# A vision tower with routed experts: a ring of four PSUM banks, result rows moved into the first layer, and a gate fed by the residual sum

### Which function is being tuned?

```python
def tower(x):
    h = patches(x) @ W.T + b                      # 1024 tokens of 256
    h = h + attention(layernorm(h))               # 16 heads, softmax(A1) - lamb * softmax(A2), then layernorm * gamma + beta
    h = h + experts(layernorm(h))
    return h

def experts(x):                                   # 8 experts, 2 per token, cap = 269 slots each
    probs = softmax(xf @ Wg)
    topv, topi = top_k(probs, 2)
    gates = topv / sum(topv)
    pos = place of the choice among those of its expert, in token order
    keep = pos < cap                              # the rest is dropped
    h = gelu(expert_in @ W1 + b1)                 # 269 x 256 @ 256 x 1024
    y = h @ W2 + b2                               # 269 x 1024 @ 1024 x 256
    return sum over the token's two choices of gates * keep * y
```

### Which lines change?

In the expert phase the first layer's tiles take turns in four banks (0, 1, 2, 7) in place of three. The transposed slots move from bank 7 to bank 6, which they share with the transposed result rows. PE transposes the results of the expert before ahead of the fifth tile of the first layer, and ACT copies them out behind the fifth gelu; the roundings of the next expert's first weights stand behind gelus 1, 3, 7 and 8 in place of 2, 4, 6 and 8.

In the pipeline the gate's transposes read the residual sum h, no longer the normalized row: the gate weights get their column means subtracted once ahead of the pipeline (a matmul with ones, two DVE operations), which takes off the row's mean, and 1/std enters as the scale of ACT's exp. The running count starts from e*269 in place of zero, its matmul stands first, and the destination is worked out with fewer steps (the maximum of the place and a trash row if over the limit). POOL sends a group's rows one tick later, behind the next group's rstd; the rounding of expert 0's first weights moves one tick forward, and their subtraction on POOL is done in two halves in ticks 6 and 7.

The declarations are left out here.

```diff
...
-        xt_whole = bank[7].rearrange("p (c s) -> p c s", c=DC)
+        ring = [bank[0], bank[1], bank[2], bank[7]]
+        xt_whole = bank[6].rearrange("p (c s) -> p c s", c=DC)
         xt_rest = bank[3][:, 0:DC * ST].rearrange("p (c s) -> p c s", c=DC)
...
                       allow_small_or_imprecise_dtypes=True).then_inc(made, 1)
+            pool.iota(prev[0:1, :], pattern=[[CAP, E]], base=0, channel_multiplier=0,
+                      allow_small_or_imprecise_dtypes=True).then_inc(made, 1)
             pool.affine_select(out=ident[:, :], in_=ident[:, :], compare_op=ALU.not_equal, fill=1.0, base=0,
...
                                pattern=[[-S, GI], [0, S]], channel_multiplier=1).then_inc(made, 1)
-            pool.wait_ge(made, 15)
+            pool.wait_ge(made, 16)
             pool.affine_select(out=same[:, :, :], in_=same[:, :, :], compare_op=ALU.is_ge, fill=0.0, base=S - 1,
...
-            def split_first(e):
-                for q in range(WQ):
+            def split_first(e, first, last):
+                for q in range(first, last):
                     pool.wait_ge(w1_rounded, e * WQ + q + 1)
...
                     power(ln2_var, ln2_rstd, var[:, 1:2], rstd[:, 1:2], d)
+                if d >= 1:
+                    send_rows(d - 1)
                 if 0 <= b < G:
...
                     power(lno_var, lno_rstd, var[:, 0:1], rstd[:, 0:1], c)
-                if d >= 0:
-                    send_rows(d)
                 if a + 2 < G:
                     embed_power(a + 2)
-                if a == G - 1:
-                    split_first(0)
+                if G - 2 <= a < G:
+                    split_first(0, 2 * (a - G + 2), 2 * (a - G + 3))
...
                 tick(t)
+            send_rows(G - 1)
...
                 if e + 1 < E:
-                    split_first(e + 1)
+                    split_first(e + 1, 0, WQ)
                 if e >= 1:
...
                     act.wait_ge(ld_ready, d + 1)
-                    act.activation(le[:, :], ld[:, :], ACT.Exp).then_inc(le_ready, 1)
+                    act.wait_ge(ln2_rstd, d + 1)
+                    act.activation(le[:, :], ld[:, :], ACT.Exp, scale=rstd[:, 1:2]).then_inc(le_ready, 1)
                 if 0 <= b < G:
...
                     columns_out(a + 1)
-                if a == G - 2:
+                if a == G - 3:
                     act.wait_ge(emb_done, G)
...
                     act.activation(w2_hi[:, e % 2, c], w2_sb[:, e % 2, c], ACT.Copy).then_inc(w2_rounded, 1)
-
-            def gelu(e):
-                for j in range(HC):
-                    h = bank[j % 3][:, 0:NS]
-                    act.wait_ge(l1_done, e * HC + j + 1)
-                    act.activation(h, h, ACT.Gelu_apprx_tanh, bias=b1_sb[:, e, j:j + 1]).then_inc(h_done, 1)
-                    if e + 1 < E and j % 2 == 1:
-                        round_first(e + 1, j // 2)
-
-            def slots_out(e):
-                act.wait_ge(xt_done, (e + 1) * 2)
-                if e >= 2:
-                    act.wait_ge(l1_done, (e - 1) * HC)
-                act.activation(x_hi[:, e % 2, :, 0:SP2 * P], xt_whole, ACT.Copy)
-                act.activation(x_hi[:, e % 2, :, SP2 * P:CAP], xt_rest, ACT.Copy).then_inc(x_rounded, 1)
...
+            def gelu(e):
+                for j in range(HC):
+                    h = ring[j % 4][:, 0:NS]
+                    act.wait_ge(l1_done, e * HC + j + 1)
+                    act.activation(h, h, ACT.Gelu_apprx_tanh, bias=b1_sb[:, e, j:j + 1]).then_inc(h_done, 1)
+                    if e + 1 < E and j in (0, 2, 6, 7):
+                        round_first(e + 1, (0, 2, 6, 7).index(j))
+                    if e >= 1 and j == 4:
+                        rows_out(e - 1)
+
+            def slots_out(e):
+                act.wait_ge(xt_done, (e + 1) * 2)
+                if e >= 2:
+                    act.wait_ge(l1_done, (e - 1) * HC)
+                act.activation(x_hi[:, e % 2, :, 0:SP2 * P], xt_whole, ACT.Copy)
+                act.activation(x_hi[:, e % 2, :, SP2 * P:CAP], xt_rest, ACT.Copy).then_inc(x_rounded, 1)
+
             act.wait_ge(small_in, 48)
...
                 gelu(e)
-                if e >= 1:
-                    rows_out(e - 1)
                 if e + 1 < E:
...
             dve.wait_ge(made, MADE)
+            dve.wait_ge(wg_sum, 1)
+            for c in range(DC):
+                ins = dve.scalar_tensor_tensor(out=wgc[:, c, :], in0=bank[7][:, D:D + E], scalar=-1.0 / D, in1=wg_sb[:, c, :],
+                                               op0=ALU.mult, op1=ALU.add)
+            ins.then_inc(wg_ready, 1)
...
                 dve.wait_ge(wo_read, g + 1)
-                then(dve.scalar_tensor_tensor(out=h_sb[:, g, :], in0=t1[:, :], scalar=rstd[:, 0:1], in1=h_sb[:, g, :],
-                                              op0=ALU.mult, op1=ALU.add))
+                dve.scalar_tensor_tensor(out=h_sb[:, g, :], in0=t1[:, :], scalar=rstd[:, 0:1], in1=h_sb[:, g, :],
+                                         op0=ALU.mult, op1=ALU.add).then_inc(hn_ready, 1)
+                dve.wait_ge(hn_ready, g + 1)
                 then(dve.bn_stats(stat[:, 1, :], h_sb[:, g, :]))
...
                 dve.tensor_scalar(xrow[:, g % 2, 0:D], h_sb[:, g, :], mv[:, 1, 0:1], rstd[:, 1:2],
-                                  ALU.subtract, ALU.mult).then_inc(x2_ready, 1)
+                                  ALU.subtract, ALU.mult)
                 dve.tensor_copy(xrow[:, g % 2, D:D + 1], token[:, g:g + 1])
...
                 m = did(dve.tensor_tensor(gs[:, 0:1], top[:, 0:1], top[:, 1:2], ALU.add))
-                if g >= 1:
-                    dve.wait_ge(cum_done, g)
-                    settled(m)
-                    n = did(dve.tensor_tensor(prev[:, :], prev[:, :], sel[:, :], ALU.add))
                 settled(m)
...
                 settled(n)
+                if g >= 1:
+                    dve.wait_ge(prev_ready, g)
                 dve.tensor_tensor(sel[:, :], oh[:, 0, :], oh[:, 1, :], ALU.add).then_inc(sel_ready, 1)
+                then(dve.tensor_scalar(limit[:, :], topf[:, :], float(CAP), float(CAP), ALU.mult, ALU.add))
...
                 dve.wait_ge(cum_read, g + 1)
-                then(dve.reduce_sum(pos[:, :], junk[:, :, :], AX.X))
-                dve.tensor_scalar(keep[:, :], pos[:, :], float(CAP), None, ALU.is_lt)
-                then(dve.scalar_tensor_tensor(out=dest[:, :], in0=topf[:, :], scalar=float(CAP), in1=pos[:, :],
-                                              op0=ALU.mult, op1=ALU.add))
-
-                then(dve.tensor_tensor(dsc[:, :], dest[:, :], trash[:, g, :], ALU.subtract))
-                then(dve.tensor_tensor(dsc[:, :], dsc[:, :], keep[:, :], ALU.mult))
-                dve.tensor_tensor(send[:, g, :], dsc[:, :], trash[:, g, :], ALU.add).then_inc(send_ready, 1)
+                then(dve.reduce_sum(dest[:, :], junk[:, :, :], AX.X))
+                then(dve.tensor_tensor(over[:, :], dest[:, :], limit[:, :], ALU.is_ge))
+                then(dve.tensor_tensor(over[:, :], over[:, :], trash[:, g, :], ALU.mult))
+                dve.tensor_tensor(send[:, g, :], over[:, :], dest[:, :], ALU.max).then_inc(send_ready, 1)
+                dve.tensor_tensor(prev[:, :], prev[:, :], sel[:, :], ALU.add).then_inc(prev_ready, 1)
...
                         dve.wait_ge(l2_done, e * DC)
-                    h = bank[j % 3][:, 0:NS]
+                    h = ring[j % 4][:, 0:NS]
                     dve.tensor_copy(hid_hi[:, j, :], h).then_inc(h_rounded, 1)
...
             def gate_logits(g):
-                pe.wait_ge(x2_ready, g + 1)
+                pe.wait_ge(hn_ready, g + 1)
                 if g >= 1:
...
                 for c in range(DC):
-                    mm = pe.transpose(bank[7][:, c * P:(c + 1) * P], xrow[:, g % 2, c * P:(c + 1) * P], ident[:, :])
+                    mm = pe.transpose(bank[7][:, c * P:(c + 1) * P], h_sb[:, g, c * P:(c + 1) * P], ident[:, :])
                 mm.then_inc(x2t_done, 1)
...
                 pe.wait_ge(x2t_ready, g + 1)
+                if g == 0:
+                    pe.wait_ge(wg_ready, 1)
                 for c in range(DC):
-                    mm = pe.matmul(bank[7][:, D:D + E], x2T[:, c, :], wg_sb[:, c, :], start=(c == 0), stop=(c == DC - 1))
+                    mm = pe.matmul(bank[7][:, D:D + E], x2T[:, c, :], wgc[:, c, :], start=(c == 0), stop=(c == DC - 1))
                 mm.then_inc(lg_done, 1)
...
+                pe.wait_ge(ld_ready, g + 1)
+                if g >= 1:
+                    pe.wait_ge(prev_ready, g)
+                pe.matmul(bank[7][:, D + E:D + 2 * E], ones[:, :], prev[:, :], start=True, stop=False)
                 pe.wait_ge(sel_ready, g + 1)
-                pe.matmul(bank[7][:, D + E:D + 2 * E], upper[:, :], sel[:, :], start=True, stop=False)
-                pe.matmul(bank[7][:, D + E:D + 2 * E], ones[:, :], prev[:, :], start=False, stop=True).then_inc(cum_done, 1)
```

(36 more changed lines are left out.)

### What does the profiler show before the change?

One profiled execution on the slowest core, in us unless ns is written; L12 is line 12 of the kernel. 1 busy time (PEld: TensorE's weight loads), 2 busy tenths in 40 slices (PEclk: granted clock), 3 DMA queues, 4 the chain that ended last, 5 costly groups with the idle time before them and its releaser, 6 DMA issues.

```text
span 300.4 us, 6118 instructions
## 1 busy us (share of the span) xinstructions
PE 243.4 (81%) x2272; PEld 221.2 (74%) x2272; DVE 188.9 (63%) x582; ACT 134.3 (45%) x308; POOL 134.3 (45%) x159
## 2 busy tenths in 40 slices
PE   0977897999999999548621199999999999999950
PEld 0766695899898989436411199998989898989940
DVE  4233454468686887555446168888787979797710
ACT  1020544254454587324105055657484848483410
POOL 6000413044445454764033033575757666666164
PEclk9999999799999999955765579999999999999995
DMA  7912293222434252501010654466747383303033
GB/s 201 351 47 78 41 329 91 71 58 89 116 119 147 93 179 73 195 0 38 18 53 19 204 205 151 169 196 159 214 141 220 135 247 111 37 2 37 2 37 37
DMA packets 14758, 35.38 MB, mean 118 GB/s; under 512 B 3397, under 2 KB 7434, under 8 KB 12682
## 3 DMA queue, kind: packets, MB, share of 16 engines
q1 hardware_dynamic: 11402, 30.66, 30.8%
q0 software_dynamic: 3328, 4.34, 8.3%
HBM read 25.00 MB, written 7.90 MB: 109 GB/s over the span
## 4 chain that ended last, share of the span: by engine, by line
PE 48%; DVE 17%; SPq 11%; DMA 8%; POOL 6%; issue 4%; ACT 3%; POOLq 1%; ACTq 0%; DVEq 0%
DVE hid_lo L766 7%; DVE hid_hi L764 6%; PE psum L816 6%; SPq L238 6%; PE psum L992 5%; PE psum L993 5%; PE psum L994 5%; PE psum L837 4%; PE psum L850 3%; PE psum L796 3%; DMA b_sb<-in_b 3%; PE psum L863 3%; PE psum L975 2%; POOL xbuf L372 2%; PE psum L873 2%
## 5 line engine op out<-in xcount | busy, mean ns | idle before, releaser
L334 POOL TENSOR_TENSOR w_lo<-w_sb,w_hi 128x512 fp32r<-128x512 f32 x32 | 41.0, 1284 | 38.4 <-ACT w_hi L414 38.4
L511 ACT ACTIVATE psum<-psum,b_sb 128x270 f32<-128x270 f32 x64 | 29.2, 457 | 43.4 <-PE psum L977 43.4
L390 POOL DMA_INDIRECT out<-yr,back x24 | 36.8, 1535 | 20.3 <-ACT yr L531 10.6
L975 PE MATMUL psum<-x_hi,w_hi 128*128 128x270 f32 x128 | 41.3, 323 | 1.6 <-issue 1.6
L992 PE MATMUL psum<-hid_hi,w_hi 128*128 128x270 f32 x128 | 37.7, 294 | 0.0
L976 PE MATMUL psum<-x_lo,w_hi 128*128 128x270 f32 x128 | 37.3, 292 | 0.0
L977 PE MATMUL psum<-x_hi,w_lo 128*128 128x270 f32 x128 | 37.3, 291 | 0.0
L994 PE MATMUL psum<-hid_hi,w_lo 128*128 128x270 f32 x128 | 36.8, 288 | 0.0
L993 PE MATMUL psum<-hid_lo,w_hi 128*128 128x270 f32 x128 | 36.8, 288 | 0.0
L325 POOL TENSOR_TENSOR rstd<-var,half 128x1 f32<-128x1 f32 x24 | 13.6, 567 | 46.9 <-DVE var L575 23.0
L764 DVE CAST hid_hi<-psum 128x270 fp32r<-128x270 f32 x64 | 27.9, 436 | 7.3 <-ACT psum L511 7.3
(11 more groups left out here) (135 smaller groups left out, 511.9 us busy)
## 6 DMA issues: line engine op xcount, KB each, us to landing
w_sb<-in_w SPq DMA_DIRECT2D x16, 1024.0 KB, 5.2
x_sb<-in_xh SPq DMA_DIRECT2D x8, 384.0 KB, 4.0
xbuf<-empty SPq DMA_DIRECT2D x8, 260.0 KB
xg<-xbuf SPq DMA_DIRECT2D x8, 260.0 KB
kblk<-kT SPq DMA_DIRECT2D x64, 32.0 KB, 2.0
out<-h_sb SPq DMA_DIRECT2D x8, 128.0 KB
wt_sb<-in_wt SPq DMA_DIRECT2D x1, 768.0 KB, 5.5
wk_sb<-in_wk SPq DMA_DIRECT2D x1, 512.0 KB, 7.8
```

Source lines behind the costliest of these rows:

```text
L334: pool.tensor_tensor(w1_lo[:, e % 2, c], w1_sb[:, e % 2, c], w1_hi[:, e % 2, c], ALU.subtract).then_inc(w1_split, 1)
L390: pool.indirect_dma_start(out=out[:, :], out_offset=bass.IndirectOffsetOnAxis(ap=back[0:n, e % 2, t:t + 1], axis=0), in_=yr[0:n, e % 2, t, ...
L511: act.activation(h, h, ACT.Gelu_apprx_tanh, bias=b1_sb[:, e, j:j + 1]).then_inc(h_done, 1)
L975: pe.matmul(h, w1_hi[:, r, k], x_hi[:, r, c, :], start=(c == 0), stop=False)
```

### How fast was the old version?

| | before |
|---|---|
| time, median of 3 runs | 302.23 us (301.57 to 304.88) |
| profiled execution | 302.4 us, span 300.4 us |
| busy over the span | PE 243.4, DVE 188.9, ACT 134.3, POOL 134.3 us |
| 131 to 149 us: busy PE, DVE; granted clock | 14.16, 10.19 of 18 us; 0.61 |
| 149 to 163 us: busy PE, DVE; granted clock | 3.20, 7.73 of 14 us; 0.60 |
| 232.0 to 246.6 us (one expert): busy PE, DVE, ACT, POOL; clock | 14.25, 12.24, 9.22, 9.77 of 14.6 us; 1.00 |
| first gelu of four experts in a row starts at | 217.81, 232.44, 247.06, 261.65 us |

### What was predicted before the run?

One dependent chain over four engines bounds the drain; in each expert DVE's splits limit the first layer and PE the second. 302.2 less 11 (drain) and 6 (experts) gives 285 us, range 280 to 291.

### Did it help?

New time over old: 0.950, so faster.

The changed kernel takes 287.34 us (median; 286.36 to 290.34) beside 302.8 us before; the ratio is 0.950, with a 95% interval of 0.941 to 0.959. The profiled execution took 287.1 us, its span is 285.0 us, 15.4 less than before.

The account below looks back on a forecast made before the run.

Parts of the forecast that it names:

- 11 in the drain: Token pipeline draining, about 120 to 163 us: shortening the dependent chain over PE, ACT, DVE and POOL saves 11 us.
- 6 in the experts: Expert phase: 0.8 us less per expert, seven and a bit times, saves 6 us.
- the two places: The draining token pipeline, bound by one dependent chain, and the expert phase at 14.6 us per expert.
- the waits that were to go: Group 5's rstd behind POOL, group 7's gate transposes after h_sb (3.2 us), PE's second layer behind DVE's splits.
- Freeing rstd from four subtractions: Group 5's rstd: two of four POOL subtractions move a tick earlier, rstd waits until about 124, not 129.8; 5.5 us.
- The tick between: Drain tick between group 5's rstd and the last group: pf's last ACT copies end at 142.4, so some 2 us return.
- The last group: Group 7's gate transposes start 3.2 us sooner from h_sb, and the count gets shorter; about 3.8 us.
- The experts: Expert period falls from 14.6 to about 13.8 us, 0.8 us each, with four banks and result transposes inside the first layer.
- ACT's row copies in mid-layer would push DVE into the period: First expert layer: copies (1.25 us) delay gelus five to eight; with DVE's 12.9 us of work, about 13.8 per expert.
- The way to slower: Expert phase: waiting row copies block gelus in ACT's queue, 2.5 us per expert, 20 in all, 311 us; slower 0.02.

### Why was the prediction right, and where it missed?

The forecast was 285 us (280 to 291), from 302.2 less 11 in the drain and 6 in the experts. Measured were 287.34 us, and by stages 9.2 in the drain and 6.2 behind it, which is 7.5 in the experts less 1.3 at the end. The direction, the two places and the waits that were to go held. One step failed: it left out what GpSimd's subtractions do to VectorE, and brought 2.1 us in place of 5.5. That the total is off by only 2.3 us is in part luck, since 1.3 us of TensorE's clock, which no step had counted, and 1.5 us more from the experts stood against it and against the loss at the end. Below, a tick runs from the first statistics of one group's output projection to those of the next; tick 10 ends with the last group's first send.

**The main cause.** The kernel became faster because two serial stretches got shorter. First, in the drain of the token pipeline, where a chain over four engines sets the time, ticks 8 to 10 take 31.7 us (14.32 + 8.19 + 9.18) in place of 42.5 (17.65 + 11.65 + 13.17), of which the tick ahead of them gives 1.24 back. Second, each expert takes 13.54 us in place of 14.60. With the expert phase alone put back to three banks and the old order, the kernel took 295.28 us and the period was 14.63, while the drain kept its gain but for 1.07 us in a tick where the output projection ran at half clock.

**Freeing rstd from four subtractions: 5.5 us forecast, 2.1 measured.** The step said that rstd (1/std of group 5's second normalization, in tick 8) would be ready at about 124 in place of 129.8 us, as POOL would do only two of expert 0's weight subtractions ahead of it. POOL was free as early as that, at 125.30 in a tick that starts 1.45 us later than before, but rstd ran at 126.93 because its input from DVE came late. The step left out what the subtractions do to DVE beside them. In the tick that took over the first two, and again in the next, two DVE operations on 128x2 elements with both inputs in SBUF took 1.23 and 1.20 us in place of 0.16: each stood until one subtraction of POOL (1.25 us) was over. That cost 1.24 us in tick 7 and left tick 8 with a gain of 3.33. With all four subtractions behind the last send the operations took 0.16 us everywhere, tick 7 took 11.81 us as before the change and tick 8 11.72, so the freed rstd and what comes with it are worth 5.9 us (17.65 less 11.72), of which 0.4 is TensorE's clock in the gate's matmuls; that kernel took 284.34 us. The gate's new source has no part in this: with the gate fed by the normalized row again, tick 8 took 13.81 us, no longer than in the changed kernel. With all four in tick 7, as before the change, four DVE operations stood 1.2 to 1.3 us each and tick 8 took 16.50. The kernel before escaped this by accident: the send ahead of the subtractions kept POOL waiting 1.18 us for DVE's last routing step, the subtractions began at 124.91, and DVE stood still from 124.83 to 130.39. Moving the send removed that barrier. This last point is read from the traces; no run put the send back alone.

**The tick between: 2 us forecast, 3.46 measured.** Its schedule gained about what was said: the attention values start 5.43 us after the tick does, in place of 7.57. With the gate fed by the normalized row again it was 6.07, so 0.6 of the 2.1 us come from the gate's source. The rest is TensorE's clock: the attention values took 1.08 us in place of 1.94 and the output projection 1.13 in place of 1.60, together 1.33 us, at a granted clock of 0.79 over the tick in place of 0.67. What brought the clock back sooner stays open. With the expert phase put back, an edit that touches nothing here, the projection took 2.05 us and the tick 9.26, so not all of the gain can be counted on.

**The last group: 3.8 us forecast, 3.99 measured.** The gate's transposes start 3.2 us sooner after h_sb, 0.53 in place of 3.76 us, as forecast from the gap before. With the gate fed by the normalized row again, they started after 2.53 us, the kernel took 291.27 us, and this stretch was 1.69 us longer: about 2.0 of the 3.2 us come from the gate's new source, 1.2 from the send's new place behind rstd. The shorter routing brings 0.7 more (1.87 in place of 2.57 us from the matmul on the selection to the send).

**The experts: 0.8 us each forecast, 1.06 measured.** That the first layer was held by DVE's splits and that PE could open its second layer about 7.5 us after the first was right (7.41; 8.48 before). Too pessimistic was the step that ACT's row copies in mid-layer would push DVE into the period and make it 13.8 us. The copies do open two gaps in DVE's work (0.2 and 0.5 us), but DVE has that much to spare: it is busy 12.12 us of a period, where the step had put its work at 12.9. PE runs without a stop: 13.54, for the 13.6 that PE's work alone had been put at. Both halves of the edit are needed. With three banks and the transposes in the middle the period was 14.07, half of the gain; with four banks and the transposes and copies left at the end it was 16.96 in the profiled execution, 2.4 more than before the change, because the slots' transposes share a bank with the result rows and wait 1.73 us for the copies, after which PE ran at half clock for 3.4 us. That kernel's executions took 298.12 to 306.85 us.

**The end, not forecast: +1.33 us.** The adds of the last expert into DRAM queue behind those of the expert before. The last expert's rows are ready as soon after PE's last transposes as before, but POOL issues the first add 2.05 us after them (0.69 before), as the earlier adds land only at 275.6. They in turn start at 269.07, behind a conversion of the token numbers (back) at 268.16, which stands on DVE behind the last split. This is read from the chain of waits; no run tried it.

**The way to slower** (row copies that block gelus and cost 2.5 us per expert) did not occur with the copies in the middle, where their inputs are ready. That a wait for the row copies can cost more than the fourth bank brings is what the kernel with four banks and late copies shows.

### What carries over to other kernels?

When an operation of one engine is moved off another's path, look at what the receiving stretch runs beside it: a filler on GpSimd that reads SBUF belongs where DVE does nothing with two SBUF inputs, and an in-order wait ahead of it may have been what kept the two apart. One more buffer in a ring and the order of the work between its uses are to be changed together; each alone brought half of the gain or a loss. In a drain, take each consumer's input from the first value that determines it, and put side effects such as sends behind the next link of the chain.

### What did the runs show that was not expected?

With four banks and late copies, a stop of 1.73 us on PE once per expert was enough to bring the granted clock to 0.52 in the two microseconds that begin 1.3 us after it, and cost 1.5 us more (7.65 in place of 6.13 for the second layer), in each of six periods in a row. One execution of the same kernel took 8 us less than the profiled one, at a mean clock of 0.929 in place of 0.897; it has no timeline, but by its clock PE ran at half for less of it. The stops of up to 0.35 us in the kernel before left the clock at 1.00.

The start of the expert phase is at half clock for a time that differs between executions without any edit there: from 2 to 4 us after the first expert matmul it is 0.80 in the changed kernel, and it is 0.50 until 6 us with the subtractions behind the last send, so first to second expert takes 13.48 us in one and 14.86 in the other. With the expert phase put back it is 0.50 until 4 us and 0.55 in the next 2 us, though the subtractions stand where they do in the changed kernel. That, the first 110 us (108.27 to 111.88) and the clock in ticks 8 and 9 make up most of what the times of these variants differ by beyond their edits.
